# GNN and mixture-of-experts layer on one core: a gather ring of 64 tiles, a relay by fours, other orders in the preparation

## The edit

The ring has 32 pairs (64 tiles) and takes all of `ffn_w`; the edge weights `wT` have a buffer of their own. The relay still announces each pair, but reads its table and gives places back for four pairs (a quad) at a time, four quads late; GpSimd waits once in four pairs. The table `free_at` is made for quads alone, from the last edge of each, read by its own small DMA. GpSimd no longer waits for the coefficients after 12 pairs. On VectorE the node statistics go ahead of the step tables. The three parts of the coefficient table are matmuls that add in PSUM, and the sum on VectorE goes. W1 and W2 are both loaded after the main loop, one expert at a time, W1 from the sync engine's queue and W2 from ScalarE's, the biases first.

```diff
-RING = 16
+RING = 32
+QUAD = 4
-        wT = ffn_w[:, WT0:]
+        wT = sb("wT", [P, NCOL * P])
-        ring = ffn_w[:, RING0:RING0 + RING * 2 * D]
+        ring = ffn_w[:, 0:RING * 2 * D]
 # sync engine
-            def relay(slot, turn, m, lagged):
+            def landed(slot, turn):
                 sp.wait_ge(ring_in[slot], turn * 32 + 32)
                 sp.sem_inc(gathered, 2)
-                if lagged:
-                    at = sp.value_load(free_at[0:1, bass.ds(m - LAG, 1)], min_val=1, max_val=QMAX + 1)
-                    sp.wait_ge(S_used[-1], at)
-                    sp.sem_inc(released, 1)
+            def release(quad):
+                at = sp.value_load(free_at[0:1, bass.ds(quad, 1)], min_val=1, max_val=QMAX + 1)
+                sp.wait_ge(S_used[-1], at)
+                sp.sem_inc(released, QUAD)
+            def relay(turn, k, lagged):
+                for u in range(QUAD):
+                    landed(k * QUAD + u, turn)
+                if lagged:
+                    release(turn * QUADS + k - LAG)
...
+            sp.wait_ge(acc_zero, NBLK + 2)
+            for e in range(NE):
+                sp.dma_start(w1_of[:, e, :, :], W1[e, :, :].rearrange("(h p) n -> p h n", p=P)
+                             ).then_inc(w_in[e], 16)
 # GpSimd
-                    if first and k == EARLY:
-                        pool.wait_ge(coef_ok, COEFS)
-                    if not first:
-                        wait_apart(pool, released, m0 + (k - RING + 1), (h_out, HOUT))
+                    if not first and k % QUAD == 0:
+                        wait_apart(pool, released, m0 + (k - RING + QUAD), (h_out, HOUT))
 # TensorE
-            def comps(to, buf, c):
-                return t.matmul(to, onehot[buf][:, c * P:(c + 1) * P],
-                                comp_parts[:, :, :].rearrange("p k n -> p (k n)"), start=True, stop=True)
+            def comps(par, unit, buf, c):
+                for k in range(3):
+                    mm = t.matmul(products[par][:, unit * 4 * B:(unit + 1) * 4 * B], onehot[buf][:, c * P:(c + 1) * P],
+                                  comp_parts[:, k, :], start=(k == 0), stop=(k == 2))
+                return mm
+                pe.wait_ge(w_in[e], 32)
 # ScalarE
-            act_.dma_start(w1_sb.rearrange("p (k n) -> p k n", n=H),
-                           W1.rearrange("e (h p) n -> p (e h) n", p=P)).then_inc(w_in, 16)
...
-            act_.dma_start(w2_sb.rearrange("p (k n) -> p k n", n=D),
-                           W2.rearrange("e (c p) n -> p (e c) n", p=P)).then_inc(w_in, 16)
             act_.dma_start(b1_rows[0:NE * HC, :], ...
             act_.dma_start(b2_bc, ...
+            for e in range(NE):
+                act_.dma_start(w2_of[:, e, :, :], W2[e, :, :].rearrange("(c p) n -> p c n", p=P)
+                               ).then_inc(w_in[e], 16)
 # VectorE
             scales(0)
+            statistics(2)
+            scales(1)
             dve.wait_ge(first_ok, 1)
...
-            statistics(2)
-            scales(1)
-            statistics(3)
-            scales(2)
+            for n in range(3, NT // XC):
+                statistics(n)
+                scales(n - 1)
+            scales(NT // XC - 1)
             dve.wait_ge(Q_ok, 1)
...
-                v.tensor_reduce(sums[:, 0:n].rearrange("p (m n) -> p m n", n=4 * B), products, AX.X, ALU.add
-                                ).then_inc(sums_ok, 1)
-                v.tensor_tensor(coefs, sums[:, 0:n].rearrange("p (c t b) -> p c t b", t=16, b=B),
+                v.tensor_tensor(coefs, products[par][:, 0:n].rearrange("p (c t b) -> p c t b", t=16, b=B),
                                 weights.to_broadcast(shape), ALU.mult).then_inc(coef_ok, 1)
```

More of the change, by code:

```diff
@@ L77, in gnn_moe_layer @@
     NCOL = -(-NTILE // P)
+    NQUAD = NPAIR // QUAD
+    QEDGE = QUAD * EPAIR
+    assert NQUAD * QEDGE <= E and P < NQUAD <= 2 * P
     DH = D // P
@@ L83, in gnn_moe_layer @@
     REST_MG = -(-(NTILE - NCG * CG * P) // 16)
-    COEFS = NCG * MS // 4 + REST_MG
+    GROUPS = NCG * MS // 4
+    COEFS = 2 + GROUPS + REST_MG
+    assert GROUPS % 2 == 0
     XC = 7
@@ L117, in gnn_moe_layer @@
         xin = ffn_w[:, 0:NT * D].rearrange("p (t d) -> p t d", d=D)
-        WT0 = NE * DH * H + NE * HC * D - NCOL * P
-        wT = ffn_w[:, WT0:]
+        wT = sb("wT", [P, NCOL * P])
         types_raw = ffn_w[:, NT * D:NT * D + NCOL * P].bitcast(I32)
-        assert NT * D + NCOL * P <= WT0
-        RING0 = NE * DH * H
-        ring = ffn_w[:, RING0:RING0 + RING * 2 * D]
-        EARLY = (WT0 - RING0) // (2 * D)
-        assert RING0 + RING * 2 * D <= NE * DH * H + NE * HC * D
+        assert NT * D + NCOL * P <= NE * (DH * H + HC * D)
+        ring = ffn_w[:, 0:RING * 2 * D]
+        assert RING * 2 * D <= NE * (DH * H + HC * D)
         coef = sb("coef", [P, (NTILE + STEP) * B])
@@ L169, in gnn_moe_layer @@
         spread_sb = [aggT[:, n * CG * P // 2:(n + 1) * CG * P // 2].bitcast(BF16) for n in range(4)]
-        sums = aggT[:, 2 * CG * P:3 * CG * P]
+        products = bank[3:5]
         idx = sb("idx", [P, 2, 2 * RING], I32)
@@ L182, in gnn_moe_layer @@
         end_b = sb("end_b", [P, NCOL])
-        tile_id = sb("tile_id", [P, NCOL])
+        quad_i = sb("quad_i", [P, 2, 2], I32)
+        quad_b = sb("quad_b", [P, 2])
+        quad_tile = sb("quad_tile", [P, 2])
         block_id = sb("block_id", [P, 4])
@@ L190, in gnn_moe_layer @@
         div_i = sb("div_i", [P, NCOL], I32)
-        last_step = sb("last_step", [P, NCOL])
+        last_step = sb("last_step", [P, 2])
         steps_tab = sb("steps_tab", [1, NT * 16], U16)
         begin_tab = sb("begin_tab", [1, NT * 16], U16)
-        free_at = sb("free_at", [1, NCOL * P // 2], I32)
+        free_at = sb("free_at", [1, NQUAD], I32)
         ones16 = sb("ones16", [P, P], BF16)
@@ L233, in gnn_moe_layer @@
         small_in = sem("small_in")
+        quad_in = sem("quad_in")
         bases_in = sem("bases_in")
@@ L248, in gnn_moe_layer @@
         oh_used = sem("oh_used")
-        sums_ok = sem("sums_ok")
         coef_ok = sem("coef_ok")
-        w_in, b_in = sem("w_in"), sem("b_in")
+        w_in, b_in = [sem(f"w_in{e}") for e in range(NE)], sem("b_in")
         idx_ok = sem("idx_ok")
@@ L315, in _ @@
         def _(sp):
-            sp.wait_ge(pads, 5)
+            sp.wait_ge(pads, 6)
             for k in range(4):
@@ L345, in _ @@
             sp.dma_start(h_dram[(NT - 1) * P:N, :], xin[0:LAST, NT - 1, :]).then_inc(h_out, 16)
-            def relay(slot, turn, m, lagged):
+            QUADS = RING // QUAD
+            def landed(slot, turn):
                 sp.wait_ge(ring_in[slot], turn * 32 + 32)
                 sp.sem_inc(gathered, 2)
-                if lagged:
-                    at = sp.value_load(free_at[0:1, bass.ds(m - LAG, 1)], min_val=1, max_val=QMAX + 1)
-                    sp.wait_ge(S_used[-1], at)
-                    sp.sem_inc(released, 1)
-            sp.wait_ge(tables, 6)
-            for m in range(RING):
-                relay(m, 0, m, m >= LAG)
-            with sp.Fori(1, NPAIR // RING) as turn:
[L360 to L363, removed]
-            sp.sem_inc(gathered, STEP)
+            def release(quad):
[5 more added lines that the diff above has]
+                    landed(k * QUAD + u, turn)
+                if lagged:
+                    release(turn * QUADS + k - LAG)
+            sp.wait_ge(tables, 3)
+            for k in range(QUADS):
+                relay(0, k, k >= LAG)
+            with sp.Fori(1, NPAIR // RING) as turn:
+                for k in range(QUADS):
+                    relay(turn, k, True)
+            left = NPAIR % RING
+            for k in range(left // QUAD):
+                relay(NPAIR // RING, k, True)
+            for k in range(left // QUAD * QUAD, left):
+                landed(k, NPAIR // RING)
+            sp.sem_inc(gathered, STEP)
+            sp.wait_ge(acc_zero, NBLK + 2)
+            w1_of = w1_sb.rearrange("p (e h n) -> p e h n", h=DH, n=H)
+            for e in range(NE):
+                sp.dma_start(w1_of[:, e, :, :], W1[e, :, :].rearrange("(h p) n -> p h n", p=P)
+                             ).then_inc(w_in[e], 16)
         @block.gpsimd
@@ L374, in _ @@
             g.memset(types_raw[:, (NCOL - 1) * P:], 0).then_inc(pads, 1)
+            g.memset(quad_i[:, :, :], 0).then_inc(pads, 1)
             g.memset(ones[:, :], 1.0).then_inc(pool_own, 1)
@@ L397, in gathers @@
                 for k in range(n):
-                    if first and k == EARLY:
-                        pool.wait_ge(coef_ok, COEFS)
-                    if not first:
-                        wait_apart(pool, released, m0 + (k - RING + 1), (h_out, HOUT))
-                    if k == RING - 1:
+                    if not first and k % QUAD == 0:
+                        wait_apart(pool, released, m0 + (k - RING + QUAD), (h_out, HOUT))
+                    if k == RING - 1 and after:
                         indices(1 - half, m0 + RING, after)
```

(112 more changed lines are left out.)

## The program it belongs to

```python
h = layernorm(x)
weight = einsum('rb,bio->rio', w_comp, bases)        # 32 types from 8 bases
msg = einsum('ni,rio->nro', h, weight)[src, type] * norm
x = x + relu(segment_sum(msg, dst))
g = layernorm(x)
mask = one_hot(top_k(g @ Wg + bg, 2))                # two experts of each node
y = gelu(einsum('td,edh->teh', g, W1) + b1)          # exact gelu
x = x + einsum('ted,te->td', einsum('teh,ehd->ted', y, W2) + b2, mask)
```

## Where the time went without the edit

| | before |
|---|---|
| median of the runs | 3178.17 us |
| profiled execution: its own time / its span | 3181.68 us / 3179.9 us |
| mean granted clock of TensorE | 0.867 of full |
| PE busy (share of the span) | 2373.6 us (75%) |
| VectorE busy | 1111.7 us (35%) |
| ScalarE busy | 676.0 us (21%) |
| GpSimd busy | 1854.0 us (58%) |
| gathers of the main loop | 1612, 1555.3 us busy |
| DMA share, mean of 40 slices | about 0.3 outside the first slice |

### One profiled run, no edit

How to read it: one execution, slowest core, us unless ns; L and a number is a source line. 1 busy time by engine, 2 the same in 40 slices (tenths; PEclk the granted TensorE clock), 3 DMA queues, 4 the chain that set the end, 5 groups by cost and what they waited for, 6 DMA issues and landing times.

```text
span 3179.9 us, 53092 instructions
## 1 busy us (share of the span) xinstructions
PE 2373.6 (75%) x10342; PEld 1923.0 (60%) x10343; DVE 1111.7 (35%) x4175; ACT 676.0 (21%) x1717; POOL 1854.0 (58%) x1895
## 2 busy tenths in 40 slices
PE   4467777768777777777767777777767777799997
PEld 2245566656565656666656655565656656588886
DVE  6662333333333333333333333333433333311111
ACT  4331111111111111111111111111111111233332
POOL 1336566656666666666656666666666665266665
PEclk6788888888888889888888888888888888899999
DMA  6133333333333333333323333333333332343443
GB/s 203 40 119 94 88 94 92 89 87 89 87 92 95 90 94 89 96 91 91 95 86 92 89 93 89 92 89 91 94 91 91 94 92 78 95 66 64 65 66 58
DMA packets 147252, 285.52 MB, mean 90 GB/s; under 512 B 33642, under 2 KB 90012, under 8 KB 147100
## 3 DMA queue, kind: packets, MB, share of 16 engines
q0 software_dynamic: 97824, 238.37, 28.5%
q10 hardware_dynamic: 29492, 30.76, 2.9%
q1 hardware_dynamic: 19912, 16.12, 1.6%
HBM read 253.11 MB, written 33.09 MB: 90 GB/s over the span
## 4 chain that ended last, share of the span: by engine, by line
PE 31%; another core or an unknown queue 21%; issue 16%; DVEq 7%; DVE 6%; SPq 5%; DMA 4%; POOL 2%; ACT 1%; ACTq 1%; POOLq 0%
PE psum L563 20%; PE psum L582 7%; SPq L352 4%; DMA coef<-xn_scratch,gidx 4%; DVE S L1053 4%; DVEq L292 3%; DVEq L1053 2%; POOL coef L433 1%; DVEq L1044 1%; PE psum L667 1%; PE psum L677 1%; PE psum L574 1%; SPq L354 1%; POOL out_rows L425 1%
## 5 line engine op out<-in xcount | busy, mean ns | idle before, releaser
L408 POOL DMA_INDIRECT ffn_w<-h_scratch,idx x1612 | 1555.3, 965 | 1009.8 <-SPq L354 471.1
L563 PE MATMUL psum<-ffn_w,S 128*128 x4704 | 1343.3, 444 | 551.5 <-SPq L350 235.4
L563 PEld LDWEIGHTS psum<-ffn_w,S 128*128 128x128 f32 x4704 | 1019.2, 224 | 789.5 <-issue 627.1
L1053 DVE SCALAR_TENSOR_TENSOR S<-nodes,dstT,coef 128x128 f32 (+1 forms) x2352 | 666.8, 347 | 643.0 <-issue 470.2
L744 ACT ACTIVATE blk<-psum 128x256 f32<-128x256 f32 x392 | 150.4, 384 | 1683.4 <-remote 874.9
L582 PE MATMUL psum<-bases_sb,aggT 128*128 128x256 f32 x1568 | 353.3, 382 | 15.6 <-issue 9.8
L582 PEld LDWEIGHTS psum<-bases_sb,aggT 128*128 128x128 f32 x1568 | 300.4, 192 | 61.3 <-issue 13.1
L425 POOL DMA_INDIRECT out_rows<-coef,sidx x104 | 167.0, 1606 | 102.5 <-DVE coef L1234 85.9
L753 ACT ACTIVATE aggT<-psum 128x256 f32<-128x256 f32 x392 | 145.4, 371 | 357.0 <-remote 242.5
L574 PE MATMUL psum<-ident,blk 128*128 128x128 f32 x784 | 159.4, 287 | 60.5 <-ACT blk L744 55.9
L1066 DVE SCALAR_TENSOR_TENSOR x<-psum,xt 128x256 f32<-128x256 f32 x49 | 20.8, 425 | 505.8 <-remote 283.4
(11 more groups left out here) (169 smaller groups left out, 1079.8 us busy)
## 6 DMA issues: line engine op xcount, KB each, us to landing
ffn_w<-h_scratch,idx POOLq DMA_INDIRECT x1612
ffn_w<-in_L_ffn_W ACTq DMA_DIRECT2D x2, 4096.0 KB
xt<-in_x ACTq DMA_DIRECT2D x48, 128.0 KB
out_rows<-x ACTq DMA_DIRECT2D x48, 128.0 KB
xn_scratch<-xn ACTq DMA_DIRECT2D x48, 128.0 KB
ffn_w<-in_x SPq DMA_DIRECT2D x6, 896.0 KB, 11.0
h_scratch<-ffn_w SPq DMA_DIRECT2D x6, 896.0 KB
bases_sb<-in_L_gnn_bases ACTq DMA_DIRECT2D x1, 2048.0 KB
```

Of the source, the lines that this page charges most:

```text
L408: g.indirect_dma_start(out=ring[:, at:at + D], out_offset=None, in_=h_dram, in_offset=bass.IndirectOffsetOnAxis(ap=idx[:, half, 2 * k + t: ...
L563: mm = t.matmul(acc[jj % 2][:, 0:D], S[:, jj % 2 * STEP + u, :], ring[:, bass.ds((first + u) % (2 * RING) * D, D)], start=False, stop=Fals ...
L1053: op = v.scalar_tensor_tensor(S[:, jj % 2 * STEP + u, :].rearrange("p (b n) -> p b n", n=WIN), window, dstT[:, bass.ds(first + u, 1)], c.t ...
```

## Measured

Change in run time: +2.6%.

| | before | after |
|---|---|---|
| median of ten runs | 3184.06 us (3170.73 to 3194.0) | 3265.55 us (3260.89 to 3274.76) |
| ratio, 95% interval | | 1.0262 (1.0244 to 1.0281) |
| profiled execution: time / span | 3181.68 / 3179.9 us | 3264.3 / 3262.6 us |
| granted clock of TensorE, mean | 0.867 | 0.857 |
| coefficient matmuls, first to last | 75.5 to 201.0 us | 66.3 to 224.5 us |

The account below looks back on a forecast made before the run. It took the main loop to be held by the relay making GpSimd and TensorE wait in turn, no engine being full. Loop gain 320, preparation loss 10, experts' gain 8: 3178 - 320 + 10 - 8 = 2860 us, range 2730 to 3020 us.

Parts of the forecast that it names:

- TensorE's 235 us: Main loop: TensorE's whole wait for the relay's announcements, 235 us, was to go through the larger ring and rarer table reads.
- The relay's slowness: Main loop: the relay was said to make GpSimd (471.1 us) and TensorE (235.4 us) wait in turn.
- A steadier TensorE: Main loop: step records at 3.4 us for twelve would near 2.76 us; 40% of some 260 us taken, 105 us.
- 10 us lost: Preparation: VectorE's sum (45.0 us) and TensorE's 50.1 us wait go, tripled matmuls cost up to 78 us more; net 10 us lost.
- head start: Before the main loop: GpSimd's early gathers, whose gain was counted inside the loop's 320 us.
- At the experts' start: After the main loop: W2's 10.60 us issue no longer precedes the 8.46 us biases, but W1 must load; 8 us gained.
- The way to slower: Whole kernel: waits only change names, no loop gain, matmuls cost 78 less 50 us, late weights 20 us; about 3225 us; slower 0.05.

## Looking back

### Why the prediction was wrong

The forecast was 2860 us and faster; the kernel took 3265.55 us, 2.6% slower than before. The main cause: while GpSimd issues gathers without a break, the other engines start their instructions late or hardly at all, and the change took away the breaks. With the relay (the sync engine's loop that announces gathered rows to TensorE and gives their places back to GpSimd) giving places back by fours, the mean row of gathers issued without a break rose from 7.1 to 10.6, and the time deeper than 12 us in a row from 92 to 403 us. With one pause behind every eight gathers, and nothing else altered, the changed kernel went from 3277.57 to 3102.29 us on one chip, 2.8% below the kernel before.

- *GpSimd and TensorE wait for the relay in turn, so more places in the ring and rarer table reads give back TensorE's 235 us.* Both waits stood in the trace of before, and the 235 us for announcements did go; GpSimd's wait for places grew, from 471.1 to 658.1 us (94.2 us of it ahead of the loop's first steps). The step that failed is the next one: taking the announcements' wait as time won. It supposed that gathers are a neutral background. Without any gather (TensorE fed with zeros) the coefficient stage of the preparation took 73.1 us; with all gathers issued without a break it took 2288.7 us, and TensorE started 177 matmuls in 500 us. The waits for release were GpSimd's pauses, in which the others caught up. In the loop, TensorE's time came back as 152 us more of waiting for ScalarE's copies `blk` and 84 us more for its copies `aggT`, and the starved time (late starts that no semaphore explains), summed over TensorE and VectorE, rose from 174 to 407 us.
- *The relay's slowness is the delay to be cured.* Its slowness was at least in part a symptom: before, the sync engine itself was starved for 559 us, and as it gave back one pair's place at a time, the rows of gathers stayed short. With the relay pair by pair again and the large ring kept, the kernel is 0.5% slower than before, not 2.6%.
- *A steadier TensorE gains 105 us of clock.* Each record of a step cost 276 ns after (1286.8 us / 4670) instead of 286, some 47 us; the 500 us stretches of the loop kept a granted clock of 0.85 to 0.86, where it was 0.85 to 0.87 before, and the matmuls with the bases became slower, 400 ns instead of 382.
- *In the preparation the tripled matmuls cost more than the sum on VectorE gives, 10 us lost.* The wrong cause: 1212 small matmuls are busy 13.7 us longer than 404, and with the early gathers cut to 24, as before, the coefficient stage took 103.5 us instead of 125.5 and was done at 170.2 us instead of 201.0. Of the 50.1 us that TensorE waited for VectorE's sum, two waits of 10.37 and 12.41 us lay beside the early gathers, where VectorE stood still as well: not all of it was the sum's price. The 22.6 us lost are the price of 64 gathers ahead of the loop; I had counted them as a head start. Taking back 40 of them brought the first step from 232.3 to 178.1 us.
- *At the experts' start 8 us are gained.* Nothing was: 39.8 and 39.5 us from the last step to the first expert matmul. 10.60 us of issue and 8.46 us of biases left the chain, but the last load of `x`, 10.48 us beside W1's, and the last tile's routing came into it.
- *The way to slower: waits change their names, the loop gains nothing, 3225 us.* The waits did change their names, and the loop even lost 59 us; I gave slower 0.05. That the 3225 us lie near the 3265.55 is luck: they held 28 us for the tripled matmuls and 20 us for the late weights, and neither cost came, while the loss by the gathers was not in them. The trace of before held the warning: beside its 24 early gathers VectorE and TensorE stood still for stretches of 10 us.

What it is that unbroken gathers take from the other engines stays open. The DMA engines' share was only 0.32 in the stretch with 177 matmuls, so it is not their bandwidth. The late starts there lie about 0.7 us or a multiple of it apart. The Trainium skill, Runtime: NRT & Kernel Launch, section Instruction fetch mechanics, says that each sequencer fetches its instructions by a DMA queue of its own. The same section of the Trainium skill says that TensorE holds 2048 instructions, by which a body of some 240 instructions would not be fetched again at each pass. The trace agrees with both as far as it goes: the kernel with all gathers issued without a break left 25 packets of instruction queues in its span, and none from 1000 to 1500 us, where TensorE started 177 matmuls. So, as far as these records go, the late starts were not waiting for a fetch of instructions.

Two more things are open. No run shows what the larger ring and the relay by fours are worth by themselves, since the kernel before was not run with the same pause. And the pause was tried only behind every eight gathers.

### What to carry to other kernels

An engine's idle time at a full ring can be what keeps the rest of the core alive: before giving a stream of indirect DMAs more room, compare how fast the other engines work inside its long rows and in its pauses. Where starts 0.7 us or a multiple apart, which no semaphore explains, grow with the length of a row, try to bound the row with a wait on its own landing (the sum under "issue" alone is no sign: it was larger in the faster kernel with the pause), and let it run ahead only where nobody else is on the critical path. Look at the total, not at the wait that vanished: a wait taken from one releaser can come back under another.

### What the runs showed of the hardware

- Beside indirect DMAs issued every 1.25 us TensorE's starts got sparser with the length of the row: in the main loop 3.5 matmul records per us in the first 8 us, 1.1 from 16 to 20 us. In the coefficient stage the first gaps of 0.46 us came 4 us after the first gather (66.27 us), and gaps of 2 us and more from 80.84 us on. With 1612 gathers in one row it came to one matmul in about 2.8 us (500 us / 177), and the granted clock stood at 0.50, the level of 1.2 GHz, for over 2200 us.
- From the start of the last gather (2318.8 us) it took 6.5 us until TensorE started matmuls in groups again (2325.3 us); in the kernel after, behind its 64 early gathers, 10.6 us (145.6 to 156.2 us).
- 12 matmuls of 32 columns, three that add up in each of four places, took 0.45 to 0.53 us in undisturbed stretches. Four such groups took the place of one VectorE sum of 1551 ns. The coefficient stage took 73.1 us with them and without gathers, 103.5 us beside 24 early gathers, and 125.5 us before, beside 24 as well.
